# Work at the stage starts of a selective-scan kernel: z products on GpSimd, half a gate tile moved, B's first row spread on TensorE

**Profiler page.** The page is one execution under the profiler, slowest core; times in us unless marked ns, Lnnn a source line. Parts: engine busy times, 40 slices in busy tenths (PEclk is TensorE's granted clock), DMA queues, the critical chain, the costliest instruction groups (busy, mean ns, idle before and its releaser), DMA issues.

```text
span 1121.1 us, 12277 instructions
## 1 busy us (share of the span) xinstructions
PE 1086.2 (97%) x4302; PEld 581.8 (52%) x4302; DVE 928.9 (83%) x741; ACT 672.4 (60%) x850; POOL 734.9 (66%) x406
## 2 busy tenths in 40 slices
PE   5999999999999999999999999999999999989998
PEld 3444455555445555654443345555554555655543
DVE  3897899999999998995314469999999999999720
ACT  3224577877657887764023357888776588877310
POOL 3000799999568999980410039999995699999211
PEclk9999999999999999999999999999999999999999
DMA  7664479999945999998511134999996299998941
GB/s 246 223 206 151 151 163 246 248 227 215 230 155 149 236 247 252 203 205 304 189 38 38 37 121 117 246 253 238 212 220 213 91 237 244 246 231 196 283 178 38
DMA packets 62450, 216.49 MB, mean 193 GB/s; under 512 B 6794, under 2 KB 6922, under 8 KB 61876
## 3 DMA queue, kind: packets, MB, share of 16 engines
q0 software_dynamic: 16128, 88.09, 38.8%
q1 hardware_dynamic: 44676, 121.93, 33.3%
q10 hardware_dynamic: 1584, 5.68, 1.3%
HBM read 104.61 MB, written 22.98 MB: 114 GB/s over the span
## 4 chain that ended last, share of the span: by engine, by line
POOL 38%; PE 29%; issue 19%; DVE 9%; DMA 3%; ACT 2%; POOLq 0%; SPq 0%; DVEq 0%
POOL ub L647 28%; POOL yT L657 10%; PE psM L1124 9%; PE psM L1064 8%; PE psA L875 4%; PE psT L1039 3%; DVE hb L1301 3%; DMA w_ts<-w_gu_scratch 2%; PE psM L907 2%; DVE hid L1151 2%; PE psA L1009 1%; DVE xc L1292 1%; DVE xc L1272 1%; PE psM L892 1%; DVE hb L1151 0%
## 5 line engine op out<-in xcount | busy, mean ns | idle before, releaser
L647 POOL TENSOR_TENSOR ub<-dtx,bn 128x1024 f32<-128x1024 f32 x256 | 672.7, 3092 | 234.8 <-DMA bn<-ss_rows_scratch 186.7
L1301 DVE TENSOR_TENSOR_SCAN hb<-psA,ub 128x1024 f32<-128x1024 f32 x256 | 576.0, 2274 | 15.0 <-POOL ub L647 13.4
L761 ACT ACTIVATE psA<-dt,cc 128x1024 f32<-128x1024 f32 x256 | 286.0, 1119 | 116.7 <-DVE hb L1301 115.6
L907 PE MATMUL psM<-xnT,w_ts 128*126 128x512 f32 x704 | 328.8, 595 | 7.5 <-DMA w_ts<-w_gu_scratch 5.4
L1039 PEld LDWEIGHTS psT<-ident,hb 128*128 128x128 f32 x1920 | 221.8, 141 | 144.7 <-issue 79.2
L1039 PE MATMUL psT<-ident,hb 128*128 128x128 f32 x1920 | 256.6, 275 | 4.4 <-DVE hb L1301 2.0
L785 ACT ACTIVATE yc<-psT,ssm 128x512 f32<-128x512 f32 x336 | 217.2, 680 | 40.1 <-PE psT L1039 35.6
L907 PEld LDWEIGHTS psM<-xnT,w_ts 128*126 128x126 f32 x704 | 121.1, 189 | 115.4 <-issue 107.3
L657 POOL DMA_DIRECT2D yT<-yc x112 | 165.2, 1475 | 18.7 <-DMA yT<-yc 10.7
L1064 PE MATMUL psM<-w_dn,hid 126*128 126x512 f32 x352 | 163.3, 594 | 0.0
L875 PE MATMUL psA<-xnT,w_ts 128*128 128x512 f32 x256 | 114.7, 599 | 0.0
(11 more groups left out here) (86 smaller groups left out, 589.1 us busy)
## 6 DMA issues: line engine op xcount, KB each, us to landing
yT<-yc POOLq DMA_DIRECT2D x112, 768.0 KB, 9.6
bn<-ss_rows_scratch SPq DMA_DIRECT2D x68, 512.0 KB, 6.5
w_ts<-w_gu_scratch SPq DMA_DIRECT2D x44, 504.0 KB, 6.7
w_ts<-w_in_dram SPq DMA_DIRECT2D x32, 256.0 KB, 5.3
z_scratch<-hid SPq DMA_DIRECT2D x32, 256.0 KB, 8.7
hb<-z_scratch SPq DMA_DIRECT2D x16, 512.0 KB, 7.0
w_gu_scratch<-hid ACTq DMA_DIRECT2D x11, 504.0 KB, 4.8
yT<-x_dram SPq DMA_DIRECT2D x8, 512.0 KB, 8.8
```

What stands on the lines that cost most here:

```text
L647: pool.tensor_tensor(ub[:, u % UB, :], dtx[:, i, :], bn[:, t, :], ALU.mult).then_inc(s_u, 1)
L761: act.activation(psA[:, i % 2, :], dt[:, i, :], ACT.Exp, scale=negA[:, h * DH + i, bass.ds(n, 1)]).then_inc(s_a, 1)
L907: mm = pe.matmul(psM[0:IM, gu, :], w_ts[:, t, at:at + IM], xnT[:, k, h * CH:(h + 1) * CH], start=(k == 0), stop=(k == HK - 1))
L1301: dve.tensor_tensor_scan(hb[:, t * DH + i, :], psA[:, i % 2, :], ub[:, unit(b, h, n, i) % UB, :], 0.0, ALU.mult, ALU.add).then_inc(s_scan, 1)
```

**Timings so far.**

- median of 3 runs: 1120.55 us
- profiled execution: time, span: 1122.93 us, 1121.1 us
- TensorE busy: 1086.2 us (97%)
- VectorE busy: 928.9 us (83%)
- GpSimd busy: 734.9 us (66%)
- ScalarE busy: 672.4 us (60%)
- chain that ended last: GpSimd 38%, TensorE 29%, issue 19%, VectorE 9%, DMA 3%
- granted clock, mean: 0.998

**Reference program.**

```python
xn = layernorm(x)
xp, z = split(xn @ in_proj_w)                       # 512 -> 2 x 1024
xc = silu(causal_conv4(xp) + conv_b)
ssm = xc @ x_proj_w.T                               # 1024 -> 32 + 16 + 16
dt_r, Bm, Cm = rmsnorm of the three parts of ssm
dt = softplus(dt_r @ dt_proj_w.T + dt_bias)
h = exp(dt * A) * h + dt * Bm * xc                  # per channel and state, along the tokens
y = (sum over states of h * Cm + D * xc) * silu(z)
s = y @ out_proj_w.T
q(v, w) = v @ ((w.q - 7.5) * w.scale * 0.005).T + 0.02 * (v @ w.A @ w.B)
g = silu(q(silu(q(xn, gate)) * q(xn, up), down))    # 512 -> 1376 -> 512
out = x + s * g
```

**Change tried.**

- In second halves the products with z of blocks 1 to 3 go from VectorE to GpSimd, between its first inputs.
- The second half (four steps) of the third gate tile is dealt out in the stage, in all four stages; `TURNED` grows by 4, and the list of loads is sorted anew.
- In first halves, B's first row is spread over all partitions by transposes of a broadcast column on TensorE and one copy on VectorE; the others still go by DRAM. VectorE's products `dt * xc` for two blocks come ahead of the copy of the rows that are stored.
- The dt projection lies in four groups of 32 partitions instead of two, and is issued for two blocks at a time.
- At the beginning, the input loads come ahead of the channel constants, statistics are followed at once by their scale, and the first projection starts after four normalised blocks.
- `x_proj` is issued later, mostly in pairs of blocks.
- The last output block is computed and stored in two column halves, its sum on VectorE.

```diff
-STEPS = [[(kind, i, s) for kind, i in tiles[FILL:] for s in range(2 * HK)] + ... for tiles in TILES]
+STEPS = [[(kind, i, s) for kind, i in TILES[h][FILL - 1:]
+          for s in range(HK if (kind, i) == ("g", FILL - 1) else 0, 2 * HK)] + ... for h in range(HALVES)]
-TURNED = [123, 127]
+TURNED = [127, 131]
+X_PROJ = [(), (), (0, 1), (), (2, 3), (), (4, 5), (6,)]
...
-SP_ORDER = [[("z", 0, 0), ("z", 0, 1), ("G", 2), ("G", 3), ("B", 2), ("G", 4), ("B", 3), ("Z", 1), ("B", 4), ("G", 5),
+SP_ORDER = [[("z", 0, 0), ("z", 0, 1), ("G", 2), ("G", 3), ("B", 2), ("B", 3), ("G", 4), ("B", 4), ("Z", 1), ("B", 5),
...
@@ sync
-            sp.dma_start(cc[:, :, :], chan).then_inc(s_const, 16)
             load_x(0)
             load_w_in(0, 0)
+            sp.dma_start(cc[:, :, :], chan).then_inc(s_const, 16)
...
-                        load_b(0, 0)
                         load_b(1, 1)
@@ gpsimd
-                    pool.wait_ge(s_B[0], b_loads(b, h, 0))
+                    if h == 0:
+                        pool.wait_ge(s_b0c, b + 1)
+                    else:
+                        pool.wait_ge(s_B[0], b_loads(b, h, 0))
+                    def times_z(i):
+                        k = blk(b, h - 1, i)
+                        pool.wait_ge(s_zs, k + 1)
+                        pool.wait_ge(s_ybr, k + 2)
+                        pool.tensor_tensor(xc[:, i, :], xc[:, i, :], tmp[:, i, :], ALU.mult).then_inc(s_y, 1)
                     for i in range(DH):
-                        pool.wait_ge(s_dtx, blk(b, h, DH - 1 if h else i) + 1)
+                        pool.wait_ge(s_dtx, blk(b, h, DH - 1 if h or i else 1) + 1)
+                        if h and i == DH - 1:
+                            times_z(1)
                         input(0, 0, i)
+                    if h:
+                        times_z(2)
+                        times_z(3)
@@ tensor
-            for tb in range(TB):
+            for tb in range(JD):
                 layer_norm(0, tb)
...
+                    for k in range(HK):
+                        if b == 0 and m == 0 and c == 0 and k > 0:
+                            for tb in [(), (4,), (5,), (6, 7)][k]:
+                                layer_norm(0, tb)
+                        mm = in_proj(w_slot(b, m), m % 2, c, k)
...
+                def spread_b():
+                    pe.wait_ge(s_sn, 2 * b + 1)
+                    for a in range(TB):
+                        mm = pe.transpose(psT[:, a // JD, a % JD * P:(a % JD + 1) * P],
+                                          ssm[:, a, R:R + 1].to_broadcast([P, P]), ident[:, :])
+                    mm.then_inc(s_b0, 1)
...
-                    def dt_proj(h, i):
+                    def dt_proj(h, pair):
...
+                        for m in range(2):
+                            i = 2 * pair + m
+                            for c in range(HALVES):
+                                g = slice((2 * m + c) * R, (2 * m + c + 1) * R)
+                                row = r[g, :] if h else ssT[g, c * CH:(c + 1) * CH]
+                                mm = pe.matmul(psA[:, (i + 1 - h) % 2, c * CH:(c + 1) * CH], w[g, i * P:(i + 1) * P], row,
+                                               start=True, stop=True)
+                        mm.then_inc(s_dtp, 2)
...
                     def ahead(n):
-                        for q in range(4):
+                        for q in range(4 if n < FILL - 1 else 2):
                             gate_up(b, h, n, q)
                     if h == 0:
                         dt_proj(0, 0)
+                        spread_b()
+                        gate_step(b, 0, 0, 1)
+                        gate_step(b, 0, 0, 2)
                         dt_proj(0, 1)
                         turn_b_rows()
-                        for i in range(2, DH):
-                            dt_proj(0, i)
-                        for step in range(1, 2 * HK):
+                        for step in range(3, 2 * HK):
                             gate_step(b, 0, 0, step)
...
+            for e in range(2):
+                for k in range(DB):
+                    mm = pe.matmul(psT[:, e, 0:HC], xc[:, k, (TB - 1) * P:],
+                                   w_o[:, k, e * HC:(e + 1) * HC], start=(k == 0), stop=(k == DB - 1))
+                mm.then_inc(s_sp, 1)
@@ vector
                     if h == 0:
+                        dve.wait_ge(s_b0, b + 1)
+                        dve.tensor_copy(bn[:, 0, :], psT_row).then_inc(s_b0c, 1)
+                        drive(0, 0)
+                        drive(0, 1)
                         dve.wait_ge(s_bt, b + 1)
                         dve.tensor_copy(ssB, psT_row[0:2 * NS, :]).then_inc(s_bc, 1)
-                        for i in range(DH):
-                            drive(0, i)
+                        drive(0, 2)
+                        drive(0, 3)
...
                         add_skip(1)
                         silu_gate(0)
-                        times_z(1)
-                        scan(0, 0, 1)
                         hidden(0)
                         add_skip(2)
-                        times_z(2)
-                        scan(0, 0, 2)
+                        scan(0, 0, 1)
                         silu_gate(1)
                         add_skip(3)
-                        times_z(3)
+                        scan(0, 0, 2)
                         hidden(1)
                         scan(0, 0, 3)
...
+            for e in range(2):
+                half = slice(e * HC, (e + 1) * HC)
+                dve.wait_ge(s_sp, NB * TB + e)
+                dve.tensor_tensor(gt[:, TB - 1, half], psT[:, e, 0:HC], gt[:, TB - 1, half],
+                                  ALU.mult).then_inc(s_mf, 1)
+                dve.wait_ge(s_mf, out_read(NB - 1, TB - 1) + e)
+                dve.tensor_tensor(xt[:, TB - 1, half], xt[:, TB - 1, half], gt[:, TB - 1, half],
+                                  ALU.add).then_inc(s_last, 1)
```

More of the change, by code:

```diff
@@ L67 @@
 LATE_PARTS = [("z", i, c) for i in range(DH) for c in range(2)] + DOWN
-STEPS = [[(kind, i, s) for kind, i in tiles[FILL:] for s in range(2 * HK)] + [("d", j, s) for j in range(CH // P)
-                                                                            for s in range(IT)] for tiles in TILES]
+STEPS = [[(kind, i, s) for kind, i in TILES[h][FILL - 1:]
+          for s in range(HK if (kind, i) == ("g", FILL - 1) else 0, 2 * HK)] + [("d", j, s) for j in range(CH // P)
+                                                                            for s in range(IT)] for h in range(HALVES)]
 W_USES = DB + len(TILES[0]) + len(TILES[1])
@@ L140 @@
 UB = 3
+X_PROJ = [(), (), (0, 1), (), (2, 3), (), (4, 5), (6,)]
+HC = H // 2
+GR = P // R
 TH_SLOTS = {**{("z", i, c): 3 - c for i in range(DH) for c in range(2)},
@@ L186, in build @@
         wx = hb[:, DH, 0:DB * E].rearrange("p (k e) -> p k e", e=E)
-        ssT = [hb[c * R:(c + 1) * R, DH + 1, 0:CH] for c in range(HALVES)]
-        wdt = [hb[c * R:(c + 1) * R, DH + 2, 0:DH * P] for c in range(HALVES)]
+        ssT = hb[:, DH + 1, :]
+        wdt = hb[:, DH + 2, 0:DH * P]
         ssB = hb[0:2 * NS, DH - 1, :]
-        twice = hb[:, DH - 2, 0:TB * HALVES * R].rearrange("p (a c) -> p a c", c=HALVES * R)
+        four = hb[:, DH - 2, :].rearrange("p (a c) -> p a c", c=GR * R)
         sq = hb[:, DH + 3, 0:TB * E].rearrange("p (c a e) -> p c a e", c=2, e=E)
@@ L219, in late_tile, with dt_views @@
             return [hid[:, IT - 1, :], hid[:, IT - 2, :], yc[:, 0, YG - 1, :], yc[:, 0, 0, :]][t - 2]
-        def dt_views(b, c):
+        def dt_views(b):
             t = w_slot(b, w_half(1, 1))
-            return w_ts[c * R:(c + 1) * R, t, 0:CH], w_ts[c * R:(c + 1) * R, t, CH:CH + DH * P]
+            return w_ts[:, t, 0:CH], w_ts[:, t, CH:CH + DH * P]
         def w_z0(b):
@@ L299, in build @@
         s_B = [sem("s_B0"), sem("s_B1")]
+        s_b0 = sem("s_b0_spread")
+        s_b0c = sem("s_b0_copied")
         s_u = sem("s_u")
@@ L322, in build @@
         s_out = sem("s_out")
+        s_last = sem("s_last_written")
         CREDITS = {
@@ L417, in lr_bank, with b_loads @@
             return psM[:, 1, :] if part == 0 else psT[:, part - 1, :]
-        def b_loads(b, h, pair):
-            return b * (16 * HALVES * NS // 2) + (16 * (h * NS // 2 + 1)) + pair * 16
+        def b_loads(b, h, n):
+            count = (b * HALVES + h) * NS // 2 + n // 2 + 1
+            return 16 * (count - b - 1 if n % 2 == 0 else count)
         def stored(t):
@@ L446, in load_small @@
                 sp.dma_start(wx, w_x).then_inc(s_wx, 16)
-                for c in range(HALVES):
-                    sp.dma_start(wdt[c], w_dt[:, 0:DH * P]).then_inc(s_wdt, 16)
+                for g in range(GR):
+                    sp.dma_start(wdt[g * R:(g + 1) * R, :], w_dt[:, 0:DH * P]).then_inc(s_wdt, 16)
             def load_w_in(b, m):
@@ L506, in _ @@
                 sp.wait_ge(s_tact, t_use(b, TB + 2) + 2)
-                for c in range(HALVES):
```

(106 more changed lines are left out.)

17 lines of the change are left out of this document (7 added, 10 removed), and 6 rows, old and new, of the table SP_ORDER.

**Forecast.** Inside the scan stages GpSimd was taken to set the pace, though TensorE works 1086 of 1121 us. Terms 8 + 4 + 3 + 1.5 = 16.5 us off 1120.55 gave 1104 us; predicted 1104.5 us, between 1096 and 1114.

**Outcome.** Faster: a run takes 1.1% less time than it did.

The changed kernel took 1109.32 us, the median of 6 runs (1106.56 to 1114.49), against 1121.68 us for the kernel before in the same runs: a ratio of 0.9893, 95% interval 0.9861 to 0.9926. The profiled execution took 1109.98 us, with a span of 1108.2 us.

A forecast was written before the change was run, and what follows sets the result against it.

The forecast's parts named there:

- the first stages: First stage of each batch: TensorE's prelude ends about 4.5 us sooner; taken as 4 us, twice: 8 us.
- the second stages: Second stages: VectorE loses three products, TensorE half a tile, GpSimd keeps little of it; 2 us, twice: 4 us.
- the beginning: Start: first projection begins after four normalised blocks instead of eight, statistics in straighter order; about 3 us.
- the end: End: last block's sum goes from GpSimd to VectorE in halves, with shorter last product and store; about 1.5 us.
- worst case: All stages: GpSimd's six more products (17 us) and TensorE's four moved half tiles (14 us) eat all gains; 1130 us; slower 0.07.
- The early inputs: First stage: B's row spread by TensorE lets GpSimd's inputs start near 114 instead of 119.26, 5 us sooner.
- The dt projection: First-stage prelude: four row groups instead of two drop about half of TensorE's two 1.99 us groups of projection products.

**Why the prediction held in time and not in its terms.**

The time was forecast at 1104.5 us (its terms add up to 16.5 us off, 1104 us), with 1096 to 1114 as the range; it came out at 1109.32 us, 12.4 us below the 1121.68 us of the kernel before. The direction and the range were right. That the time fell into the range is in part luck, since its terms missed both ways. In the two profiles the first stages, forecast 8 us shorter in sum, came out 2.8 us longer, prelude and turns together; the second stages, forecast 4 us shorter, came out 7.6 us shorter; the beginning brought 4.7 us instead of 3, the end 1.7 instead of 1.5, and 1.8 us came from a stretch that the forecast had left out.

**The main cause of the gain.** TensorE, busy 97% of the span, stands still for less time outside the scan stages. With only the new beginning, the four partition groups in the dt projection, the later x projection and the halved last block, the kernel took 1112.89 us against 1120.76, 7.9 of the 12.4 us. In that profile TensorE stood idle 10.7 instead of 14.0 us up to the first dt projection, 1.2 instead of 2.1 us between the two sequences, and 3.4 instead of 5.2 us after the last turn; the span was shorter by 4.6, 1.8 and 1.7 us in these three places, and the stage starts had not changed. No run separates the parts. The other part that counts is the products with z on GpSimd: with the whole gate tile ahead, moving them there took the kernel from 1114.85 to 1108.73 us, and 2.0 us of TensorE's waits per second stage were gone.

**The first stages, forecast 4 us each: the failed step.** The prediction took the shortened prelude, the stretch from the dt projection to the stage's first turn, as time off the end. The preludes did become 4.3 us shorter (25.85 to 21.60 us, and 25.90 to 21.58). But half a gate tile, 3.4 us of TensorE, had only moved into the stage, and in a first stage TensorE has no room: with the whole tile ahead it was busy 159.4 of the 161.05 us of the turns. With the half tile moved these turns took 165.00 and 169.74 us. The second figure holds a wait of 3.80 us for a gate tile's weights, and a stretch behind it in which the granted clock was 0.50. With the tile put back whole and the earlier list of loads, all else as changed, the kernel took 1108.73 us, no more than the change. The prediction read the pace of the stages from GpSimd, which was busy without a gap and stood first in the chain of waits; TensorE was as full. It had named the return of the half tile only for the second stages and, for all four stages, in its worst case of 1130 us.

**The early inputs, forecast 5 us sooner.** B's first row, spread over the partitions by TensorE instead of loaded from DRAM, was to let GpSimd start earlier in a first stage. GpSimd's first input does start 5.3 us sooner after the dt projection, but the second waits for all four products `dt * xc`, whose last two took VectorE 3.31 us beside GpSimd instead of about 2.35 us. With the row by DRAM in the changed kernel the first scan came 1.6 us later after the dt projection. With the whole tile ahead and z on VectorE, the row by DRAM took 1112.89 us and the spread row 1114.85 us, with overlapping intervals: no gain that is shown. In the changed kernel the row by DRAM cost 6.9 us by the medians, of which the preludes in the profiles show 3.5; the rest stays open.

**The dt projection.** TensorE's busy time for it fell from 16.4 to 9.2 us; the forecast counted about 1 us of it for each of two groups in a first stage. With two partition groups the changed kernel took 1112.76 us, 3.4 us more, with overlapping intervals. Where only the outer parts were kept, TensorE was busy 1.6 us less in a first prelude and stood still 1.9 us more: the stage starts were as long as before. So in this kernel the saving is time only where nothing else sets the first turn. The Trainium skill, page "TensorE: Matmul & The Clock Gate", section "Why this matters for your kernels", says that matmuls of 32 rows in distinct row groups run at the same time. The trace agrees: eight such instructions take 1.14 us over four groups and 1.99 us over two.

**The second stages, forecast 2 us each.** They gave 3.8 us each in the profiles. The mechanism was only half seen: not VectorE's three products as such, but TensorE's wait for the additions that stand behind them. The start of a second stage became 2.5 us shorter by it with the whole tile ahead, and 3.6 us with the half tile moved, because then VectorE's scans set the first turn. With z put back alone the kernel took 1116.77 us, 7.5 us more. GpSimd carried the products, 2.35 us each, in time in which it had waited for scans (8.1 us in a second stage's start before), so the 17 us that the prediction's worst case charged for them fell on idle time. The half tile, which the forecast expected back in these stages, did not come back there: their turns took 165.83 and 164.16 us with it and 165.23 and 165.44 us without, and TensorE's waits for gate weights in them fell from 3.3 and 3.4 us to 0.9 and 0.4 us. Whether the half tile filled these waits or the other order of loads removed them is not shown.

**Beginning and end, forecast 3 and 1.5 us.** The second block of the first projection starts 3.4 us sooner, and the tail after the last turn is 1.7 us shorter (77.52 to 75.82 us): both near the forecast. Left out of the sum was the stretch from the last turn of the first sequence to the dt projection of the second, which is 1.8 us shorter. The later x projection lies in it and the beginning has no part in it, but no run shows the x projection alone.

**What to carry to other kernels.**

Work that leaves the prelude of a stage for the stage itself is a gain only if the engine that does it has free time there: look at how its instructions follow each other in that very stage, and not only at who stands first in the chain of waits. Here the first stages had no such time and the second ones had 3.3 us. When three engines are nearly full, gains come from the ends of the program and from short waits of the fullest engine, here 2.0 us per second stage behind products that another engine could do. A transfer replaced by faster work brings forward only the first of the operations behind it, until the next wait; follow the second one too. A total that agrees with a theory can hide parts that do not: cut it by stages.

**What was not expected of the hardware.**

- VectorE's product `xc * silu(z)` of 128 x 1024 floats took 2.35 us beside a GpSimd product, GpSimd's own time for such a product, and 1.23 us where GpSimd was idle. The Trainium skill, page "SBUF — State Buffer", section "SBUF: two separate sides", holds that of a VectorE instruction with two SBUF inputs and a GpSimd one, the one that starts first has the shared ports for its whole length. The longer time beside GpSimd agrees with it; no run here shows the ports themselves.
- After TensorE had stood 3.80 us for late weights in the third stage, its granted clock was 0.50 between 716 and 720 us, and the four instructions behind the wait took 3.78 instead of 1.88 us. Such a wait costs more than its own length.
- The same beginning, run in seven profiles, reached the first dt projection between 103.2 and 105.8 us. The difference is made in the first 20 us: the first two instructions of the first projection took 2.04 us in the four late profiles and 1.10 us in the three early ones, at a granted clock that reads 1.00 in both, so the reason is not shown. Differences of two or three microseconds between single profiles of this kernel are read by stretches, or not at all.
